# Segment sums of a state-space layer by running sums on VectorE instead of a product on TensorE, and a normalization on GpSimd

## The diff under test

For batches 1 to 3 the rates, transposed once on TensorE and copied out by ScalarE, are stored to DRAM, and each chunk's 512 rates are loaded back as a row broadcast to all 128 partitions, into the tile where its decays are to stand. VectorE turns them into segment sums with one running sum a chunk (`tensor_tensor_scan`: add the rate, multiply by a mask that is zero up to the diagonal), two chunks after each of the first four tiles' taps. ScalarE takes the exponential from SBUF. The masked rates (L2033) and the product (L1492) remain for batch 0 only. The statistics of the batch before move from behind the taps to behind the second tile's taps, its normalization from VectorE to GpSimd, and the loops over batches of VectorE and GpSimd are written out.

```diff
 # SyncE
+def load_rates(b):
+    for c in range(TB):
+        t = b * TB + c
+        sp.wait_ge(mtm_part, t - TB + 2)
+        sp.dma_start(EM[:, c, :], rates_dram[t * DI:(t + 1) * DI].partition_broadcast(P)).then_inc(rate_rows, 16)
 for b in range(NB):
+    if b == 1:
+        sp.wait_ge(cum_ready, 2)
+        sp.dma_start(rates_dram.rearrange("(r c) -> r c", c=P), RA[:, 1, 0, :]).then_inc(rate_rows, 16)
+        sp.wait_ge(rate_rows, 16)
+    if b > 0:
+        load_rates(b)
     move_c(b)
 # GpSimd
-with pool.Fori(0, NB) as b:
-    mix_batch(b)
+def normalize_last(b):
+    pool.wait_ge(tr_ready, 2 * NT + b * TB + 2)
+    for i in range(TB):
+        pool.tensor_scalar(XN3[:, i, :], X[:, b * TB + i, :], MV[:, i, 0:1],
+                           RS3[:, i:i + 1], ALU.subtract, ALU.mult).then_inc(xn_ready, 1)
+for b in range(NB - 1):
+    mix_batch(b)
+    normalize_last(b)
+mix_batch(NB - 1)
 # ScalarE
 def decay(b, c):
     act.wait_ge(em_ready, b * TB + c + 3)
-    act.activation(EM[:, c, :], ps[:, 4 + c % 2, :], ACT.Exp).then_inc(em_out, 1)
+    sums = ps[:, 4 + c % 2, :] if isinstance(b, int) and b == 0 else EM[:, c, :]
+    act.activation(EM[:, c, :], sums, ACT.Exp).then_inc(em_out, 1)
...
 for c in range(TB):
     decay(0, c)
+act.wait_ge(cum_ready, 1)
+act.activation(RA[:, 1, 0, :], ps[:, 6, 3 * NT * SH:4 * NT * SH], ACT.Copy).then_inc(cum_ready, 1)
 mix_batch(0, None)
 # TensorE
-mm.then_inc(cum_ready, 1)
+pe.transpose(ps[:, 6, 3 * NT * SH:4 * NT * SH], flat, ident[:, :]).then_inc(cum_ready, 1)
...
     for c in range(TB):
-        decay(b, c)
         last_transposes(b - 1, c)
 # VectorE
+def sum_rates(b, c):
+    dve.tensor_tensor_scan(EM[:, c, :], EM[:, c, :], RA[:, 0, :, :].rearrange("p h c -> p (h c)"), 0.0,
+                           ALU.add, ALU.mult).then_inc(em_ready, 1)
 mix_batch(0, None)
-with dve.Fori(1, NB) as b:
+dve.wait_ge(em_ready, TB + 2)
+dve.wait_ge(cum_ready, 2)
+dve.tensor_tensor(RA[:, 0, :, :], tri_le[:, :].unsqueeze(1).to_broadcast([P, SH, P]),
+                  ident[:, :].unsqueeze(1).to_broadcast([P, SH, P]), ALU.subtract).then_inc(dt_step, 1)
+dve.wait_ge(dt_step, 18)
+for b in range(1, NB):
     for ct in range(CT_TILES):
-        if ct == CT_TILES - 1:
+        taps_of(b, ct)
+        if ct == 1:
             dve.wait_ge(o_added, b * TB + 2)
-        taps_of(b, ct)
-    last_statistics(b - 1)
+            last_statistics(b - 1)
+            dve.wait_ge(ln_stat, 2 * NT + b * TB)
+            last_moments()
+        if ct == 0:
+            dve.wait_ge(rate_rows, b * (16 * TB) + 16)
+        if ct < CT_TILES - 1:
+            sum_rates(b, 2 * ct)
+            sum_rates(b, 2 * ct + 1)
     stage(b)
-    dve.wait_ge(ln_stat, 2 * NT + b * TB)
-    decay_rows(b, 0)
-    last_moments()
-    decay_rows(b, 1)
-    for c in range(TB):
-        last_normalize(b - 1, c)
-        if c + 2 < TB:
-            decay_rows(b, c + 2)
     mix_batch(b, b - 1)
```

More of the change, by code:

```diff
@@ L200, in build @@
         ys_dram = nc.dram_tensor("experts_y", [NB * S + MT * P, D], F32, kind="Internal").ap()
+        rates_dram = nc.dram_tensor("rates", [NT * DI], F32, kind="Internal").ap()
         def rows_of(dram, first, g):
@@ L396, in build @@
         out_sem = sem("out_sem")
+        rate_rows = sem("rate_rows")
         tri_ready, zero_filled, table_step = sem("tri_ready"), sem("zero_filled"), sem("table_step")
```

## The computation

```python
x = x + attention(layernorm(x), ...)
x = x + moe(layernorm(x), ...)
x = x + mamba(layernorm(x), ...)      # the change acts here
x = x + moe(layernorm(x), ...)

def mamba(u, ...):                    # 4 heads of 128, state 64
    z, xBC, dt = split(u @ W_in.T)
    dt = softplus(dt + dt_bias)
    xBC = silu(causal_conv4(xBC) + b_conv)
    x, B, C = split(xBC)
    A_dt = -exp(A_log) * dt                        # rates
    # per chunk and head: L[i, j] = exp(sum of A_dt over j < d <= i), 0 above the diagonal
    Y_diag = einsum('clhn,cshn,hcls,cshp->clhp', C, B, exp(segsum(A_dt)), x * dt)
    Y = Y_diag + (C @ states carried over chunks) * exp(cumsum(A_dt))
    g = (Y + x * D) * silu(z)
    return (g * rsqrt(mean(g * g) + eps) * norm_w) @ W_out.T
```

## Where the time went without the edit

| | |
|---|---|
| time, median of 3 runs | 1779.1 us (1776.92 to 1779.38) |
| profiled execution: its time, its span | 1773.55 us, 1771.8 us |
| busy: TensorE, VectorE, ScalarE, GpSimd | 95%, 70%, 53%, 31% |
| granted TensorE clock, mean | 0.985 of full speed |
| state-space convolution projections, first to last start | 1159.1 to 1478.2 us |

### Its profile

One profiled execution on the slowest core, in us unless ns is written; L12 is line 12 of the kernel. 1 busy time (PEld: TensorE's weight loads), 2 busy tenths in 40 slices (PEclk: granted clock), 3 DMA queues, 4 the chain that ended last, 5 costly groups with the idle time before them and its releaser, 6 DMA issues.

```text
span 1771.8 us, 27312 instructions
## 1 busy us (share of the span) xinstructions
PE 1676.4 (95%) x8974; PEld 856.9 (48%) x8975; DVE 1245.3 (70%) x2382; ACT 936.2 (53%) x1871; POOL 548.4 (31%) x744
## 2 busy tenths in 40 slices
PE   6999999999999999999998999987989999989998
PEld 3233343333333333232275699544646464647995
DVE  5888878888898887888366433677685867764334
ACT  1377767777677766777832333245363637323331
POOL 3223012230123211110413466212515160644660
PEclk8799999999999999999999999999999999999999
DMA  3222212012222112220313322400000000043226
GB/s 97 53 36 38 37 37 57 19 23 37 61 37 37 25 17 34 37 37 2 96 66 119 104 94 90 139 19 1 1 7 1 6 1 24 1 180 97 93 86 205
DMA packets 68367, 95.14 MB, mean 54 GB/s; under 512 B 11514, under 2 KB 53371, under 8 KB 67996
## 3 DMA queue, kind: packets, MB, share of 16 engines
q1 hardware_dynamic: 58994, 71.85, 16.4%
q0 software_dynamic: 7488, 20.46, 3.7%
q10 hardware_dynamic: 1770, 1.33, 0.3%
HBM read 44.13 MB, written 22.81 MB: 38 GB/s over the span
## 4 chain that ended last, share of the span: by engine, by line
PE 75%; POOL 8%; issue 6%; DVE 6%; ACT 2%; DMA 1%; SPq 1%; DVEq 0%; POOLq 0%; ACTq 0%
PE ps L1162 14%; PE ps L1135 14%; PE ps L1150 13%; PE ps L1391 4%; PE ps L1483 3%; PE ps L1115 3%; PE ps L1343 3%; PE ps L1473 3%; PE ps L1297 2%; PE ps L1302 2%; POOL experts_y L721 2%; PE ps L1401 2%; POOL G L766 2%; POOL XR L716 2%; PE ps L1260 1%
## 5 line engine op out<-in xcount | busy, mean ns | idle before, releaser
L1651 DVE TENSOR_REDUCE MX<-ps 128x1 f32<-128x512 f32 x1024 | 644.5, 683 | 62.4 <-PE ps L1135 54.9
L875 ACT ACTIVATE PB<-ps 128x512 f32<-128x512 f32 x1024 | 543.8, 600 | 221.9 <-PE ps L1150 221.0
L1135 PE MATMUL ps<-KS,QS 96*128 96x512 bf16 x1024 | 400.3, 392 | 5.5 <-DVE MX L1651 3.2
L1150 PE MATMUL ps<-QS,KS 99*128 99x512 bf16 x1024 | 346.8, 381 | 2.3 <-ACT PB L875 2.3
L1162 PE MATMUL ps<-PB,VQ 128*32 128x512 f32 x2048 | 273.5, 605 | 0.1
L1135 PEld LDWEIGHTS ps<-KS,QS 96*128 96x128 bf16 x1024 | 99.3, 97 | 308.7 <-DVE MX L1651 240.2
L1150 PEld LDWEIGHTS ps<-QS,KS 99*128 99x128 bf16 x1024 | 99.6, 98 | 125.4 <-ACT PB L875 56.2
L1391 PE MATMUL ps<-XRT,WT 128*128 128x128 f32 x1248 | 152.3, 275 | 3.2 <-DVE WT L1891 3.2
L1391 PEld LDWEIGHTS ps<-XRT,WT 128*128 128x128 f32 x1248 | 145.6, 192 | 3.7 <-issue 2.1
L716 POOL DMA_INDIRECT XR<-experts_x,IDX x78 | 79.6, 1020 | 77.9 <-PE ps L1382 61.3
L1897 DVE TENSOR_TENSOR HT<-ps,SGR 128x256 f32<-128x256 f32 x78 | 33.1, 424 | 94.9 <-ACT SGR L955 94.9
(11 more groups left out here) (250 smaller groups left out, 2470.8 us busy)
## 6 DMA issues: line engine op xcount, KB each, us to landing
QS<-HML SPq DMA_DIRECT2D x192, 64.0 KB, 2.7
KS<-HML SPq DMA_DIRECT2D x90, 128.0 KB, 4.5
ARENA<-in_w_gu SPq DMA_DIRECT2D x16, 512.0 KB, 7.5
experts_x<-XS SPq DMA_DIRECT2D x16, 512.0 KB, 2.9
XS<-experts_y SPq DMA_DIRECT2D x16, 512.0 KB, 5.6
XIN<-in_x SPq DMA_DIRECT2D x16, 256.0 KB, 4.0
X<-in_x SPq DMA_DIRECT2D x4, 1024.0 KB, 10.7
WD<-in_w_down SPq DMA_DIRECT2D x2, 2048.0 KB, 9.6
```

Of the source, the lines that this page charges most:

```text
L875: act.activation(PB[:, ks % 2, m, :], ps[:, (step * QH + m) % SCORE_BANKS, :], ACT.Exp, scale=float(HD) ** -0.5).then_inc(exp_done, 1)
L1135: pe.matmul(ps[:, ROW_BANK + unit % ROW_BANKS, :], QS[0:ROWS, q % STACKS, half, m, qt * P:(qt + 1) * P], KS[0:ROWS, q % STACKS, m, kh * HA ...
L1150: pe.matmul(ps[:, n % SCORE_BANKS, :], KS[0:SROWS, slot, m, kt * P:(kt + 1) * P], QS[0:SROWS, slot, half, m, :], start=True, stop=True).th ...
L1651: dve.tensor_reduce(MX[:, g % 2, n:n + 1], ps[:, ROW_BANK + unit % ROW_BANKS, :], AX.X, ALU.max).then_inc(max_taken, 1)
```

## Timing with the edit

Run time went up by 1.3%.

| | before | after |
|---|---|---|
| time, median of 4 runs each | 1778.01 us | 1800.7 us (1798.99 to 1804.6) |
| ratio, 95% interval | | 1.013, 1.0116 to 1.0145 |
| profiled execution: time, span | 1773.55, 1771.8 us | 1804.6, 1802.3 us |
| granted TensorE clock, mean | 0.985 | 0.968 |

The account below looks back on a forecast made before the run. Between batches TensorE, then ScalarE was taken to bound the time, with ScalarE held by VectorE's late taps. 27 us lost in three batches less some 5 us from unrolled loops gave +22 us: 1801 us, range 1784 to 1816.

Parts of the forecast that it names:

- Taking 8.3 us of products a batch off TensorE is worth at most 0.7 us: Before batch 2, ScalarE needs 9.9 us from last gate's output to last exponential; removing TensorE's decay products gains about 0.7 us each.
- A running sum takes 1.2 us: On VectorE, each of eight running sums among the taps costs 1.2 us, between a 128x512 product's 0.69 us and its double.
- ScalarE and the gates are held until the late taps are done: ScalarE, in order, starts gate outputs only after 1392 and takes gates 4 to 7 near 1405.8; last gate leaves about 1410.4.
- 9 us later in each batch: Last gate at about 1410.4 plus 9.2 us ends the exponentials near 1419.5: 9 us later, 27 us in three batches.
- Unrolled loops give back some 5 us: Loops written out on VectorE and GpSimd save some 5 us, a guess from the issue gaps.
- the forecast's sum of +22 us: Whole kernel: 27 us lost in three batches, some 5 us given back by unrolled loops, so +22 us.
- The strongest way to the other side: Sums as cheap as 0.69 us, ScalarE not held by taps, loops' register waits gone: 1770 us; faster was given 0.12.

## Afterwards

### Why the prediction was right, and where it missed

The main cause of the loss of 22.7 us (1778.01 to 1800.7 us) is the order of work on VectorE. The change puts running sums and statistics between the convolution taps of five tiles; the taps of a batch end 32.35 us after they begin, before 19.3. ScalarE, in order, waits for those taps with the evacuation and the SiLU of the late tiles (three waits, 11.25 us), its gate outputs stand behind these, TensorE has only two banks for gates and idles 7.3 us between them, and the exponentials come last. With the same sums issued behind all taps instead, nothing else changed, the kernel took 1778.93 us (before in the same runs 1776.6). With statistics and normalization behind the taps on VectorE too it took 1770.82 us, ratio 0.997 (0.9955 to 0.9985) to before. So the running sums themselves aren't what is slow. In what follows a batch's stretch is the time from its first tap to its first masked product, VectorE's product of decays and scores with which the mixing of the batch begins: 38.87 us before, 47.2 in the changed kernel.

Point by point:

- **Taking 8.3 us of products a batch off TensorE is worth at most 0.7 us, as ScalarE has well under 1 us idle from the last gate's output to the last exponential.** The direction was right, the size wrong: the 9.9 us there fell to 7.5 in every kernel without the products, and with nothing in the way this made the stretch 36.9 us instead of 38.87. "Well under 1 us idle" was a misreading of the trace of before. Under 1 us is what is left of 9.9 when durations are added up (a table load of 1.28, eight exponentials of 0.60, eight copies of 0.38), but back to back these overlap: without the products a pair follows every 0.78 us, though its two durations (0.65 and 0.40 us) add up to 1.05. In before six of the eight exponentials in fact waited for TensorE's decay products (L1492), 1.65 us in all by these rows and the three like them:

```profile
1403.53 0.60 ACT L997 ACTIVATE ARENA<-ps 128x512 f32<-128x512 f32 x1 [0.24 <-PE ps L1492]
1404.61 0.60 ACT L997 ACTIVATE ARENA<-ps 128x512 f32<-128x512 f32 x1 [0.21 <-PE ps L1492]
1406.05 0.60 ACT L997 ACTIVATE ARENA<-ps 128x512 f32<-128x512 f32 x1 [0.39 <-PE ps L1492]
```

  In the changed kernel this gain of 1.9 us a batch is hidden under 10.3 us that the order costs.
- **A running sum takes 1.2 us.** Right: 1206 ns median for 128x512, and a mean of 1232 ahead of batch 2. The figure was a guess between the 0.69 us of a product and its double. The forecast said that no row of before showed a scan. That was wrong: the routing of experts has one, in the trace of before, which would have priced it. Its row in the groups by line of VectorE, before:

```profile
L1783 DVE TENSOR_TENSOR_SCAN SC<-TE,zeros 128x256 f32<-128x256 f32 x2 | 1.4, 691 | 0.1
```

  From 256 to 512 columns the scan grows by 515 ns (1206 - 691), 2.01 ns a column; the taps take no more than 1.25 ns a column (1284 ns for 1024). The Trainium skill ("DVE: opcode table, instruction layouts, handler registers and perf-mode slots", Datapath and trigger behaviour, Feedback) says that the built-in scan runs at half throughput. The trace agrees in direction; by columns the ratio is at least 1.6. The forecast took its sum to come out about the same by that rule; twice the 0.69 us of a product is 1.38 us, an estimate that would have added 1.4 us a batch.
- **ScalarE and the gates are held until the late taps are done.** Right, and near in time: counted from the first tap of batch 2, the forecast had the taps' end at 32.4 us, the last gate's output ended by 38.1 and the last exponential at 47.2; the trace has 32.3, 38.3 and 45.8.
- **9 us later in each batch.** A little high: the stretch is 8.3 us longer where the granted clock stayed at 1.00. The mis-sized term is the one of the first point, ScalarE's 7.5 us from the last gate's output to the last exponential, put at 9.2; part of it was lost again because the first masked product starts 1.4 us after the last exponential's end, where it was 0.9.
- **GpSimd's part**, which the forecast left out: its normalization takes 16.5 us for what VectorE did in 3.2, and slows the taps and sums beside it. Moved back to VectorE, the taps ended 0.9 us a batch earlier and the kernel took 1796.97 us. The forecast's end of the taps, 32.4 us after the first, was right by luck: it added up VectorE's durations (19.3 of taps, 8 x 1.2, 2.7 and 0.6 make 32.2), which overlap, and without GpSimd beside it VectorE took 31.46.
- **Unrolled loops give back some 5 us.** No run shows it. Mixing a batch took 54.28 us instead of 54.56, twice; behind the first product of batch 3 the profiled execution is 2.1 us shorter. Together with 2.2 us that batch 0 lost, the net is near zero. So the forecast's sum of +22 us met the measured 22.7 partly by luck: 27 us for the three batches was 2 too much against 3 x 8.3 at a granted clock of 1.00, and the 5 us taken off again did not appear. Nor do the pieces close to the last microsecond. The three stretches add to 26.7 us in the profiled execution, 1.7 of it a drop of TensorE's clock in batch 3, and the two profiled executions were already 4.2 us apart where the change had not begun to act; why the medians differ by 22.7 and not by 25 stays open.
- **The strongest way to the other side**, at 1770 us, was sums of 0.69 us, a ScalarE that isn't held by the taps, and cheaper loops, all together. The price of a sum isn't what turns the sign. At 0.69 us a sum the taps would end at 32.35 - 8 x 0.52 = 28.2 us; a kernel whose taps end at just that point (statistics behind them, sums kept where they are) took 1789.42 us, still slower than before. The second of the conditions turns it, and it is a matter of order: the kernel with all of it behind the taps, at the full price of the sums, took 1770.82 us, 0.3% less than before.

What each part of the order costs, added one after the other, in us of a batch's stretch: from 36.9 with everything behind the taps, the sums among them add 6.1 (43.05), statistics and moments 3.3 (46.32), GpSimd's normalization 0.9 (47.2). In three batches that is 31 us, and the relief of TensorE gives back 5.8. The split depends on the sequence: with the statistics among the taps and GpSimd normalizing, but the sums behind, the stretch is 38.92, so that those cost 2.0 and the sums on top of them 8.3.

### What to carry to other kernels

An operation moved to an engine with idle time is free only behind the work that others wait for: the same nine or so microseconds of running sums cost 6.1 us a batch among the taps, or 8.3 with the statistics already there, and nothing behind them: the kernel with all sums behind the taps took 1778.93 us, the one without any 1778.92. So look at which instruction of that engine its next customer waits for, and put the new work after it. And judge the idle time of a dense in-order engine by the distance between the starts of its instructions where it has nothing to wait for, not by adding up durations, which overlap.

### What the runs showed of the hardware

- GpSimd's normalization of 128x256 with two per-partition scalars took, in the changed kernel, 1.21 us at least and 4.23 at most, 2.07 on average, against 0.41 on VectorE. Beside it VectorE's taps (two tiles of SBUF as inputs) went from 3.90 to 4.35 us for three, 12% more, and GpSimd was slowed more than VectorE: its eight instructions took 16.5 us there, at 1.21 us each they would take 9.7, and in the kernel without sums, with fewer VectorE instructions beside them, they took 12.6. The Trainium skill ("SBUF — State Buffer", Who interferes with whom) says that a VectorE instruction with two SBUF inputs contends with a GpSimd instruction that reads SBUF; the traces agree.
- ScalarE's instructions overlap when nothing holds them: with the exponentials read from SBUF, an exponential (128x512, 0.65 us) and a copy (128x256, 0.40 us) together took 0.78 us, in eight pairs one behind the other.
- The same idle of TensorE was not followed by the same clock. In the kernel with the sums behind the taps, after 1.95 us of idle between gates, the granted clock ahead of batch 2 was 0.69 over the next 5 us, of it 0.50, 1.2 GHz, from 1398 to 1401 us; ahead of batch 3, after 1.96 us, it was 1.00, 2.4 GHz. In the changed kernel such a drop (0.50 from 1523 to 1526 us) cost 1.7 us in batch 3: after 1.86 us of idle in both, the last two gates' eight matmuls (L1501) took 5.40 us there instead of the 3.70 of batch 2. What sets off the drop is not shown.

```profile
1420.78 3.70 PE L1501 MATMUL ps<-wz,XNT 128*128 128x512 f32 x8 [1.86 <-ACT ARENA L995]
...
1522.26 5.40 PE L1501 MATMUL ps<-wz,XNT 128*128 128x512 f32 x8 [1.86 <-ACT ARENA L995]
```
